# GRU stages placed by a table per batch, smaller last batches, earlier norm powers, and the third head's rows on ScalarE

## What was changed

Each batch gets a table (`SPREAD`, `PAIR` or `SHORT`) of the offsets at which each engine runs each GRU part, in place of fixed offsets. The batches become six of 4 tiles, three of 2 and two of 1, and a batch begins one step earlier relative to its tiles. GpSimd's power of a batch stands at the step that the table gives, instead of six steps behind its old offset of 8, and mv, rt and shift get four buffers instead of two. The psN waits follow the sorted order of its uses. The parts that ScalarE and TensorE run within a step are reordered to match the tables (not all shown below). The third head's part of S is built by ScalarE (`last_head`) instead of VectorE, with semaphores s_cc and s_s3. The semaphore that releases supT and nsT changes from s_z to s_in.

```diff
@@ -1188,14 +1188,25 @@
     SIDE = WINDOWS // 2
     BATCH = 4
     WIDE = BATCH * P
-    batches = [(4 * k, 4) for k in range(7)] + [(28, 2), (30, 2)]
-    begin = [4 * k + 6 for k in range(9)]
-    LAST = begin[-1] + 10
+    batches = [(4 * k, 4) for k in range(6)] + [(24, 2), (26, 2), (28, 2), (30, 1), (31, 1)]
+    begin = [4 * k + 5 for k in range(6)] + [29, 31, 33, 34, 35]
     batch_of = {a + i: k for k, (a, n) in enumerate(batches) for i in range(n)}
-
-    def stages(t, *offsets):
-
-        return [(k, o) for o in offsets for k in range(len(batches)) if begin[k] + o == t]
+    SPREAD = dict(sums=0, reset0=1, reset1=2, update1=3, turn=6, act0=0, act1=1, act2=2, act3=3, act4=4,
+                  new0=2, blend0=3, new1=4, blend1=5, rows0=6, rows2=7, power=12, shift=14)
+    PAIR = dict(sums=0, reset0=0, reset1=1, update1=1, turn=3, act0=0, act1=0, act2=1, act3=1, act4=2,
+                new0=1, blend0=2, new1=2, blend1=3, rows0=3, rows2=3, power=4, shift=5)
+    SHORT = dict(sums=0, reset0=0, reset1=0, update1=0, turn=2, act0=0, act1=0, act2=0, act3=0, act4=1,
+                 new0=0, blend0=1, new1=1, blend1=1, rows0=2, rows2=2, power=3, shift=3)
+    rhythm = ([SPREAD] * 4 + [dict(SPREAD, power=9, shift=11), dict(SPREAD, power=7, shift=8)] + [PAIR] * 2
+              + [SHORT] * 3)
+    LAST = max(begin[k] + rhythm[k]["shift"] for k in range(len(batches)))
+
+    def stages(t, *names):
+
+        return [(k, name) for k in range(len(batches)) for name in names if begin[k] + rhythm[k][name] == t]
+
+    uses = sorted((begin[k] + rhythm[k][name], k, name) for k in range(len(batches)) for name in ("sums", "turn"))
+    psN_free = {(k, name): uses[i - 1][1:] for i, (_, k, name) in enumerate(uses) if i}
 
...
     st = place(BATCH, 6)
-    mv = place(2, 2 * BATCH).rearrange("p b (t y) -> p b t y", y=2)
-    rt = place(2, BATCH)
-    shift = place(2, BATCH)
+    mv = place(4, 2 * BATCH).rearrange("p b (t y) -> p b t y", y=2)
+    rt = place(4, BATCH)
+    shift = place(4, BATCH)
...
-        for t in range(LAST + AHEAD):
+        for t in range(LAST + 1):
             if t < NT:
                 gather(t)
-            for k, _ in stages(t - AHEAD, 8):
+            for k, _ in stages(t, "power"):
                 power(k)
 
...
@@ -1310,6 +1319,7 @@
             if t >= 4:
                 dve.wait_ge(s_l, t - 3)
                 dve.wait_ge(s_s0, t - 3)
+                dve.wait_ge(s_s3, t - 3)
...
                 dve.wait_ge(s_pe, t + 1)
+                if t >= 2:
+                    dve.wait_ge(s_s3, t - 1)
                 ch.wait()
-                ch.mark(dve.tensor_tensor(coef[:, b, :], pe3[:, b, :], vr[:, b, :], ALU.mult))
+                dve.tensor_tensor(coef[:, b, :], pe3[:, b, :], vr[:, b, :], ALU.mult).then_inc(s_cc, 1)
             elif part == 4:
                 if t >= 2:
                     dve.wait_ge(s_sup, t - 1)
-                ch.wait()
-                shape = [P, SIDE, HEADS, HALF]
+                dve.wait_ge(s_cc, t + 1)
+                shape = [P, SIDE, HEADS - 1, HALF]
                 for side in range(2):
                     first = side * SIDE
                     last = dve.tensor_tensor(
-                        S[:, b, first:first + SIDE, HALF:K4 * HALF].rearrange("p v (k i) -> p v k i", i=HALF),
+                        S[:, b, first:first + SIDE, HALF:HEADS * HALF].rearrange("p v (k i) -> p v k i", i=HALF),
                         spread(R[:, t % 4, first:first + SIDE, :], 2, shape),
-                        spread(edges_of(coef, b)[:, chunk_of(first):chunk_of(first) + SIDE, :], 3, shape), ALU.mult)
+                        spread(edges_of(coef, b)[:, chunk_of(first):chunk_of(first) + SIDE, 0:HEADS - 1], 3, shape),
+                        ALU.mult)
                 last.then_inc(s_cf, 1)
...
@@ -1574,12 +1590,22 @@
                                       scale=value(t, chunk_of(v)))
             last.then_inc(s_s0, 1)
 
+        def last_head(t):
+            act.wait_ge(s_cc, t + 1)
+            if t >= 2:
+                act.wait_ge(s_sup, t - 1)
+            for v in range(WINDOWS):
+                at = chunk_of(v) * HEADS + HEADS - 1
+                last = act.activation(S[:, t % 2, v, HEADS * HALF:K4 * HALF], R[:, t % 4, v, :], ACT.Copy,
+                                      scale=coef[:, t % 2, at:at + 1])
+            last.then_inc(s_s3, 1)
+
         def keep_sums(t):
...
@@ -1710,11 +1738,15 @@
                 last = pe.matmul(psum[:, 0:n], w["ih"][:, j, g * P:(g + 1) * P], x, start=not of_h, stop=True)
             last.then_inc(done, 1)
 
+        def psN_is_read(k, name):
+            if (k, name) in psN_free:
+                of, what = psN_free[k, name]
+                pe.wait_ge(s_nsc if what == "sums" else s_var, of + 1)
+
         def support(k):
             n = width(k)
             pe.wait_ge(s_supc, batches[k][0] + batches[k][1])
-            if k >= 2:
-                pe.wait_ge(s_var, k - 1)
+            psN_is_read(k, "sums")
             for i in range(HEADS):
                 last = pe.matmul(psN[:, 0:n], w["gatW"][:, i, :], supT[:, k % 3, i + 1, 0:n],
                                  start=(i == 0), stop=(i == HEADS - 1))
@@ -1744,10 +1776,7 @@
 
         def turn_rows(k):
             pe.wait_ge(s_o, k + 1)
-            if k + 1 < len(batches):
-                pe.wait_ge(s_nsc, k + 2)
-            else:
-                pe.wait_ge(s_var, k)
+            psN_is_read(k, "turn")
             for i in range(batches[k][1]):
                 last = pe.transpose(psN[:, i * P:(i + 1) * P], oT[:, i * P:(i + 1) * P], m["ident"][:, :])
             last.then_inc(s_tr, 1)
...
```

More of the change, by code:

```diff
@@ L1242, in attention @@
     names = ("s_hot", "s_eo", "s_l", "s_lgt", "s_p", "s_pn", "s_me", "s_mr", "s_le", "s_pe", "s_cf", "s_s0", "s_sup",
-             "s_supc", "s_dist", "s_near", "s_stored", "s_ch4")
+             "s_supc", "s_dist", "s_near", "s_stored", "s_ch4", "s_s3", "s_cc")
     (s_hot, s_eo, s_l, s_lgt, s_p, s_pn, s_me, s_mr, s_le, s_pe, s_cf, s_s0, s_sup,
-     s_supc, s_dist, s_near, s_stored, s_ch) = (sem(n + "3", ctx) for n in names)
+     s_supc, s_dist, s_near, s_stored, s_ch, s_s3, s_cc) = (sem(n + "3", ctx) for n in names)
     names = ("s_ns", "s_nsc", "s_r", "s_z", "s_in", "s_hn", "s_gr", "s_gz", "s_hnb", "s_na", "s_nn", "s_nt", "s_ee",
@@ L1280, in _ @@
     def _(pool):
-        AHEAD = 6
         def gather(t):
@@ L1294, in power @@
             pool.wait_ge(s_var, k + 1)
-            pool.tensor_tensor(rt[:, k % 2, 0:n], rt[:, k % 2, 0:n], m["power"][:, 0:n], ALU.pow)\
+            pool.tensor_tensor(rt[:, k % 4, 0:n], rt[:, k % 4, 0:n], m["power"][:, 0:n], ALU.pow)\
                 .then_inc(s_root, 1)
-        for t in range(LAST + AHEAD):
+        for t in range(LAST + 1):
             if t < NT:
                 gather(t)
-            for k, _ in stages(t - AHEAD, 8):
+            for k, _ in stages(t, "power"):
                 power(k)
@@ L1457, in rows_of @@
                 ch.wait()
-                ch.mark(dve.bn_aggr(mv[:, k % 2, i, :], st[:, i, :]))
+                ch.mark(dve.bn_aggr(mv[:, k % 4, i, :], st[:, i, :]))
         def pair(k, first):
@@ L1465, in pair @@
                     rows_of(k, i, part)
-            if first + 2 >= n and here:
+            if first + 2 >= n:
                 ch.wait()
-                dve.tensor_scalar(rt[:, k % 2, 0:n], mv[:, k % 2, 0:n, 1], EPS, None, ALU.add).then_inc(s_var, 1)
+                if k >= 4:
+                    dve.wait_ge(s_rows, k - 3)
+                dve.tensor_scalar(rt[:, k % 4, 0:n], mv[:, k % 4, 0:n, 1], EPS, None, ALU.add).then_inc(s_var, 1)
         def shifts(k):
@@ L1472, in shifts @@
             dve.wait_ge(s_root, k + 1)
-            if k >= 2:
-                dve.wait_ge(s_rows, k - 1)
-            dve.scalar_tensor_tensor(shift[:, k % 2, 0:n], mv[:, k % 2, 0:n, 0], -1.0, rt[:, k % 2, 0:n],
+            if k >= 4:
+                dve.wait_ge(s_rows, k - 3)
+            dve.scalar_tensor_tensor(shift[:, k % 4, 0:n], mv[:, k % 4, 0:n, 0], -1.0, rt[:, k % 4, 0:n],
                                      ALU.mult, ALU.mult).then_inc(s_shift, 1)
         def gru(t):
[L1480 to L1483, removed]
+            for k, stage in stages(t, "new0", "new1", "blend0", "blend1", "rows0", "rows2", "shift"):
+                if stage == "new0":
                     candidate(k, 0, 0)
@@ L1487, in gru @@
                     yield
-                elif o == 3:
+                elif stage == "new1":
                     candidate(k, 1, 0)
                     yield
-                elif o == 4:
                     candidate(k, 1, 1)
                     yield
+                elif stage == "blend0":
                     blend(k, 0, 0)
@@ L1497, in gru @@
                     yield
-                elif o == 5:
+                elif stage == "blend1":
                     blend(k, 1, 0)
@@ L1508, in gru @@
                     yield
-                elif o == 6:
```

(61 more changed lines are left out.)

## The program it belongs to

```python
att = jnp.where(edge_adj > 0, e_plus[None, :], NEG_INF)
att = jnp.where(edge_adj < 0, e_minus[None, :], att)
att = jax.nn.softmax(att, axis=1)
return att * edge_adj @ hW                     # per head; edge_support is the mean of 3 heads
...
r = sigmoid(ir + hr); z = sigmoid(iz + hz); n = tanh(inn + r * hn)
return (1.0 - z) * n + z * hstate              # edge GRU on node_support, node GRU on edge_support
...
x = _layernorm(x + de * edge_output + dn * node_output)
```

## Baseline

| | |
|---|---|
| median of 3 runs | 887.79 us (887.77 to 888.69) |
| profiled execution | 887.42 us, span 885.7 us |
| PE, PEld busy | 641.4 us (72%), 529.0 us (60%) |
| DVE busy | 708.5 us (80%) |
| ACT busy | 475.2 us (54%) |
| POOL busy | 522.8 us (59%) |
| weighted sums, L1688 | 384 matmuls, 99.7 us |
| gathers, L1288 | 160, 164.1 us busy, 83.0 us idle before them |

### Its profile

One profiled execution on the slowest core, in us unless ns is written; L12 is line 12 of the kernel. 1 busy time (PEld: TensorE's weight loads), 2 busy tenths in 40 slices (PEclk: granted clock), 3 DMA queues, 4 the chain that ended last, 5 costly groups with the idle time before them and its releaser, 6 DMA issues. The chain is left out here.

```text
span 885.7 us, 14757 instructions
## 1 busy us (share of the span) xinstructions
PE 641.4 (72%) x3863; PEld 529.0 (60%) x3863; DVE 708.5 (80%) x2248; ACT 475.2 (54%) x1028; POOL 522.8 (59%) x630
## 2 busy tenths in 40 slices
PE   1487778777687877778764676527998859989973
PEld 1476778777687866777664574315665445555552
DVE  4999999999999999999980973036689478887874
ACT  3767576675766667676650110014565446655653
POOL 2477777676777767677776410177777777750000
PEclk9996655556755566655565655858999969999997
DMA  4546455463545546454511460122222222220001
GB/s 189 194 137 221 138 200 178 162 214 132 214 151 187 186 155 220 130 209 155 182 36 31 133 94 5 7 55 53 50 53 52 49 61 47 55 53 1 13 14 34
DMA packets 37218, 98.48 MB, mean 111 GB/s; under 512 B 11047, under 2 KB 27712, under 8 KB 33075
## 3 DMA queue, kind: packets, MB, share of 16 engines
q1 hardware_dynamic: 26322, 75.68, 25.0%
q0 software_dynamic: 10848, 22.24, 11.2%
HBM read 93.65 MB, written 4.25 MB: 111 GB/s over the span
## 5 line engine op out<-in xcount | busy, mean ns | idle before, releaser
L1288 POOL DMA_INDIRECT maskT<-node_table,idx_all x160 | 164.1, 1026 | 83.0 <-issue 44.8
L357 POOL DMA_INDIRECT G<-in_x,idx x160 | 157.9, 987 | 75.2 <-DVE idx L440 35.4
L570 PE MATMUL psT<-identb,sg 128*128 128x128 bf16 x1024 | 122.6, 300 | 90.9 <-ACT sg L517 90.9
L570 PEld LDWEIGHTS psT<-identb,sg 128*128 128x128 bf16 x1024 | 101.5, 139 | 104.3 <-issue 102.1
L387 DVE FIND_INDEX8 pos<-pay,A 128x8 uint32<-128x1024 f32 x128 | 155.8, 1218 | 0.0
L528 ACT ACTIVATE maskT<-psT 128x1024 bf16 (+1 forms) x128 | 129.9, 1015 | 12.7 <-PE psT L570 12.6
L517 ACT ACTIVATE sg<-A 128x1024 bf16<-128x1024 f32 x128 | 134.0, 1047 | 0.0
L345 POOL TENSOR_SCALAR S<-iota,rec,wt 128x128 f32<-128x128 f32 x160 | 124.6, 786 | 0.0
L1688 PE MATMUL psS<-maskT 128*128 128x256 f32 x384 | 99.7, 413 | 20.3 <-DVE maskT L1396 20.3
L1688 PEld LDWEIGHTS psS<-maskT 128*128 128x128 f32 x384 | 76.1, 205 | 33.8 <-DVE maskT L1396 23.1
L597 PE MATMUL psY<-S,G 128*128 128x128 f32 x320 | 78.9, 433 | 16.5 <-POOL S L345 10.7
(11 more groups left out here) (217 smaller groups left out, 1280.1 us busy)
## 6 DMA issues: line engine op xcount, KB each, us to landing
A<-in_adj SPq DMA_DIRECT2D x32, 2048.0 KB, 8.8
G<-in_x,idx POOLq DMA_INDIRECT x160, 6.6
maskT<-node_table,idx_all POOLq DMA_INDIRECT x160, 2.7
xt<-in_x SPq DMA_DIRECT2D x32, 64.0 KB, 8.5
H<-in_x SPq DMA_DIRECT2D x8, 256.0 KB, 3.4
node_table<-H SPq DMA_DIRECT2D x8, 256.0 KB, 7.3
out<-H SPq DMA_DIRECT2D x7, 256.0 KB, 2.3
out<-H SPq DMA_DIRECT2D x2, 128.0 KB, 1.8
```

The source lines that it names most:

```text
L357: pool.indirect_dma_start(G[:, 1 - b, c, :], None, x_d[:, :], bass.IndirectOffsetOnAxis(ap=idx[:, 1 - b, c:c + 1], axis=0))\
L570: last = pe.transpose(psT[:, g % 2, j * P:(j + 1) * P], sg[:, g % 2, j * P:(j + 1) * P], m["identb"][:, :])
L1288: pool.indirect_dma_start(G[:, t % GB, c, :], None, padded_d[:, :], bass.IndirectOffsetOnAxis(ap=e["idx"][:, t, c:c + 1], axis=0))\
```

## Measured

Change in run time: +4.3%.

The changed kernel takes 926.32 us (925.78 to 926.86, 4 runs) against 888.24 us before on the same chip: ratio 1.0428, 95% interval 1.041 to 1.0446. It is 38 us slower. The range forecast was 856 to 882 us.

The account below looks back on a forecast made before the run. The prediction took the attention stage's engines as nearly level, so a saving on one is worth only part of itself. From 887.8 us it took 14 (power), 2 (third head) and 5 (end): 867 us, range 856 to 882.

Parts of the forecast that it names:

- the third head as a gain of 2 us: Attention stage: rows leave VectorE, about 0.45 us a tile; ScalarE's added 1.5 us fits its idle time narrowly; 2 us gain.
- The strongest way to slower: ScalarE, almost 7 us a tile, delays weighted sums and gates about 1 us in some 28 steps: 892 us; slower 0.09.
- The blocked power: Attention stage: VectorE's 11.79 us wait before a batch's shift goes, 12 us off, plus 2 us for slow first weighted sums.
- The end: After the last weighted sums: 37.1 us falls to about 28, work moved ahead costs about 4; net 5 us off.
- The serial order in psN: At the end of the span: psN's serial order loses the tail gain, counted within the slower case of 892 us.

## Afterwards

### Why the prediction was wrong

It forecast 867 us, and the kernel took 926. The main cause of the measured loss is the third head's rows on ScalarE, 1.5 us more work per tile there. With only that part taken back, the changed kernel took 896.3 us, 30 us less. With the part taken back and six ScalarE copies of the same size put in its place, which nothing waits for, it took 924.9 us. So ScalarE's occupied time alone costs as much, 28.6 us. Whether the weighted sums' wait for the late rows costs something beside it, hidden by the 0.40 us a tile that VectorE saves, was not separated.

- **The step that failed: the third head as a gain of 2 us.** It argued that ScalarE had 70.2 us of idle time before its exponentials, 2.2 us a tile, so that 1.5 us more would fit. That idle time was free room only in small part. In each step ScalarE answers VectorE (exponentials, coefficients, gates) and VectorE answers it, in fixed order; ScalarE's waiting is part of that round, and work added between two answers lengthens the round. With the third head back on VectorE the changed kernel had 83.8 us of idle time before the exponentials; the third head's 48.8 us on ScalarE brought it to 75.8 us, and the spare copies' 48.9 us to 73.8 us, where about 35 us would be left had the work gone into it. Of those 48.9 us 28.6 us, 58%, showed in the time. How much fits depends on where the other parts lie: in the kernel before, the same third head took that idle time from 70.2 to 46.2 us and cost 16.7 us. Nor is this idle time by itself the measure: VectorE's old order of parts took it from 75.8 to 55.8 us with no gain in time.
- **The load was summed per tile, but it falls by step.** In a slow step (750.8 to 757.8 us) ScalarE's run of work was node rows 1.53, third head 1.52, distances 0.81, normalisation of four tiles 1.63 and three gate operations, and VectorE waited 2.95 us for the last of them. Such waits before the blends summed to 22.0 us, and to 3.5 us without the third head. The loss is not even over the steps: of four steps in a round the changed kernel typically takes 12.9, 10.3, 7.0 and 7.4 us, and with the third head on VectorE 10.6, 8.9, 7.0 and 7.1. The table also puts that blend one step nearer to its tanh (offsets 3 and 2, before 4 and 2). This goes with the higher price of the part under the new table, 30 us, than in the kernel before, 16.7 us (904.05 against 887.31 us), but the offset was not changed by itself.
- **VectorE gave up less than ScalarE took.** The two operations on VectorE took 1.02 us per tile in place of 1.42, 0.40 us saved; the same rows cost ScalarE 1.52 us. The Trainium skill ("Trainium Architecture — The Big Picture", The five engines, in one table) says that VectorE is up to about 3 times faster per element at simple arithmetic; this trace goes the same way and further, with 3.8 between the two, in six small operations against a third of two large ones.
- **The strongest way to slower was the right one, and too unlikely.** It named ScalarE's load, about 1 us in each of 28 steps, and the 28 us of it are about what was measured in sum (28.6 to 30 us), though not step by step. It was given 9% with the other losing chances. Its price of 892 us does not follow from its own terms: 887.8 us, less 14 us for the power, plus 28 us, is about 902 us with no gain at the end, and 897 us with that gain of 5 us kept. The rest up to 926 us are the gains that did not come and the longer last steps.
- **The blocked power: the mechanism holds, the net gain does not.** The wait of 11.79 us is gone (0.7 us in all), and in the changed kernel with the third head on VectorE the step that had taken 19.3 us takes 7.3 us and the next, with the slow matmuls, 7.5 us in place of 10.4: 14.9 us, for 14 forecast. Yet that kernel comes to its 29th step (by the copy of the sums from PSUM, one per step) only 3.3 us earlier than the kernel before. The step that failed here is that the rest of the stage would keep its pace under the new table. Its usual round of four steps takes 33.6 us (10.6, 8.9, 7.0, 7.1) against 31.5 us (7.8, 7.9, 9.0, 6.8). The round in which the stall had stood gained 11.3 us, the four other full rounds together lost 6.1 us, and the stage up to them 2.0 us. The wait that grew with it is the one for the turned rows, 19.6 us against 1.9 us. Ordering VectorE's parts as before took that wait to 7.2 us, but the time stayed (897.8 us), so that order is not the cause; which of the new places is, stays open. How much the earlier power alone would give was not tried.
- **The end: mis-sized, with the wrong sign.** The forecast took 9 us off the tail and charged 4 us for the work moved ahead of it. The tail shrank by 3.4 us (37.1 to 33.7) and the three steps before it grew by 18.3 us (22.2 to 40.5). The short batches are packed into one another: TensorE waits once 7.8 us for psN, until an older batch's variance is out, and cannot go on to the last weighted sums meanwhile. With the third head on VectorE, those steps took 38.6 us and the whole 896.3 us; with seven batches of four and two of two again, 24.6 us and 884.7 us, 11.5 us less. The serial order in psN had been named, but only as a loss of tail gain.

Taken in sequence: without the third head on ScalarE and without the short batches the rest of the change took 884.7 us, 2.3 us less than the kernel before in the same runs (887.05 us; ratio 0.998, interval 0.9961 to 0.9999); the short batches add 11.5 us, and the third head on ScalarE 30 us more, to 926.3.

### What to carry to other kernels

Before moving work to an engine that looks idle, ask what ends its idle time: if it is the answer of an engine that itself waits for this one, the idle is part of the round, and added work comes out as time in part (here 58% of the spare copies). The cheap probe is a few operations on a spare tile with no consumer at the very place where the work would go: it measures the price before anything is moved (here 28.6 us, where the move itself cost 30). A very large wait that an edit removes is a gain only if the time does not turn up in the next wait of the same round, so compare the length of a whole round, not the wait. Cutting the last batches shortens the tail, but count what they are packed on top of.

### What the runs showed of the hardware

After some of TensorE's waits the granted clock is lower for a while, and the matmuls that follow take longer. Two stretches of 20 us of the kernel after (TensorE, its loads, VectorE, ScalarE and GpSimd busy; then granted clock, DMA share, GB/s):

```profile
740.00:760.00 20.00, 15.63 (x60) 10.76 (x61) 11.82 (x46) 10.82 (x31) 8.38 (x9) 0.74 0.20 40
760.00:780.00 20.00, 17.54 (x97) 10.54 (x96) 15.34 (x56) 15.58 (x52) 14.70 (x14) 0.99 0.22 45
```

In the first the clock was granted at 0.74 of 2.4 GHz, so for about half of the stretch at the level of 1.2 GHz, and the twelve matmuls of one tile's weighted sums took 4.47 and 5.43 us, where before the change, at a granted clock of 1.00, they took 2.86 us. TensorE had been idle 0.99 and 0.93 us shortly before the first, 1.79 us right before the second, and 1.55 us two microseconds earlier. In the 4 us from 754 to 758 us the granted clock was 0.50, the lower level throughout. A single wait need not do it: in the kernel before, the sums at 845.72 us followed a wait of 1.26 us and ran at 1.00. The Trainium skill ("TensorE: Matmul & The Clock Gate", what's actually happening) has the same two levels and ties the lower one to idle; the trace agrees, as far as the lower level came behind waits. Over the stage the weighted sums were busy 112.4 us against 99.7 us for the same 384 matmuls. With the third head back on VectorE they were busy 102.8 us, and with the spare copies added to that 112.0 us: the copies made these matmuls 9.2 us longer. How much of that is in the 28.6 us that the copies cost was not measured.
